# A graph layer on one core: the stages before and after the edge stage are rebuilt

**Profiler page.** The page is one execution under the profiler, slowest core; times in us unless marked ns, Lnnn a source line. Parts: engine busy times, 40 slices in busy tenths (PEclk is TensorE's granted clock), DMA queues, the critical chain, the costliest instruction groups (busy, mean ns, idle before and its releaser), DMA issues.

```text
span 1640.6 us, 30873 instructions
## 1 busy us (share of the span) xinstructions
PE 1423.5 (87%) x6471; PEld 1081.7 (66%) x6472; DVE 993.1 (61%) x2652; ACT 1022.0 (62%) x2832; POOL 1062.0 (65%) x1252
## 2 busy tenths in 40 slices
PE   2968888898889988889899999999956699999996
PEld 0757676677777776668787777777722467676664
DVE  3965667666666666577767777777787232323232
ACT  0767878777777887587878987887635222222221
POOL 5457777777777777577777777777556154545454
PEclk9986999888888998797978998888889799999998
DMA  8565555555555555355655555555422200000000
GB/s 237 168 208 132 150 146 148 145 144 144 144 144 144 146 149 150 93 161 151 167 148 154 167 159 160 159 158 157 121 90 71 61 19 19 19 19 19 17 22 19
DMA packets 130540, 198.01 MB, mean 121 GB/s; under 512 B 23114, under 2 KB 103118, under 8 KB 130478
## 3 DMA queue, kind: packets, MB, share of 16 engines
q0 software_dynamic: 40384, 113.43, 25.8%
q1 hardware_dynamic: 60174, 56.97, 11.1%
q10 hardware_dynamic: 29952, 27.28, 6.7%
HBM read 171.50 MB, written 26.90 MB: 121 GB/s over the span
## 4 chain that ended last, share of the span: by engine, by line
PE 68%; DMA 13%; DVE 9%; issue 6%; DVEq 1%; POOL 1%; ACT 0%; SPq 0%; POOLq 0%; ACTq 0%
PE bank L953 22%; PE bank L1124 10%; DMA work<-table,idx 10%; PE bank L1133 9%; PE bank L943 8%; PE bank L1039 4%; DVE acc L1293 3%; PE bank L974 3%; PE bank L889 3%; PE bank L1011 3%; DMA acc<-in_x_dram 2%; PE bank L964 2%; PE bank L979 1%; DVE work L1425 1%; PE bank L882 1%
## 5 line engine op out<-in xcount | busy, mean ns | idle before, releaser
L589 POOL DMA_INDIRECT work<-table,idx x832 | 787.3, 946 | 291.3 <-issue 283.3
L953 PE MATMUL bank<-work 128*128 128x264 f32 x1664 | 504.0, 451 | 104.1 <-DVE acc L1293 99.3
L953 PEld LDWEIGHTS bank<-work 128*128 128x128 f32 x1664 | 313.4, 211 | 239.4 <-issue 112.5
L1293 DVE TENSOR_TENSOR acc<-acc,bank 128x264 f32 x832 | 356.8, 429 | 46.2 <-DVE acc L1293 6.2
L943 PEld LDWEIGHTS bank<-aa,work 128*128 128x128 f32 x1664 | 250.3, 216 | 25.4 <-issue 6.5
L710 ACT ACTIVATE work<-iota_f,dl 128x128 f32<-128x128 f32 x832 | 263.4, 388 | 4.5 <-issue 4.5
L1283 DVE TENSOR_TENSOR work<-work,bank 128x1024 f32<-128x1024 f32 x208 | 251.0, 1207 | 1.8 <-ACT bank L730 1.8
L943 PE MATMUL bank<-aa,work 128*128 x1664 | 226.7, 270 | 4.8 <-ACT work L723 4.8
L848 ACT ACTIVATE work<-bank,work 128x512 f32<-128x512 f32 (+1 forms) x104 | 68.9, 662 | 252.0 <-PE bank L1124 251.5
L1305 DVE TENSOR_TENSOR work<-work,bank 128x32 f32<-128x32 f32 x208 | 38.8, 186 | 240.5 <-PE bank L943 133.6
L728 ACT ACTIVATE work<-work 128x32 f32<-128x32 f32 x208 | 47.3, 227 | 219.1 <-DVE work L1311 218.6
(11 more groups left out here) (213 smaller groups left out, 1661.5 us busy)
## 6 DMA issues: line engine op xcount, KB each, us to landing
work<-dst_rows ACTq DMA_DIRECT2D x208, 128.0 KB, 3.1
work<-table,idx POOLq DMA_INDIRECT x832, 2.9
table<-work SPq DMA_DIRECT2D x6, 1056.0 KB, 4.7
xn_d<-acc SPq DMA_DIRECT2D x6, 1024.0 KB, 7.3
work<-xn_d SPq DMA_DIRECT2D x24, 256.0 KB
work<-in_x_dram SPq DMA_DIRECT2D x24, 256.0 KB
xa_d<-work SPq DMA_DIRECT2D x24, 256.0 KB
work<-xa_d SPq DMA_DIRECT2D x24, 256.0 KB, 2.7
```

The costliest lines, as they stand in the source:

```text
L589: pool.indirect_dma_start(out=gath[:, j, :], out_offset=None, in_=table[:, :], in_offset=bass.IndirectOffsetOnAxis(ap=idx[:, j:j + 1], axi ...
L953: last = pe.matmul(bank[SUMS[t]][:, 0:ROW], oh[j % 4][:, t, :], gath[:, 4 * (j % 4) + t, :], start=True, stop=True)
L1293: dve.tensor_add(sums, sums, bank[SUMS[t]][:, 0:ROW]).then_inc(added[t], 1)
```

**Starting point.**

| what | us |
|---|---|
| time, median of 3 runs (lowest to highest) | 1635.47 (1633.87 to 1638.59) |
| the profiled execution's own time | 1642.36 |
| its span | 1640.6 |
| preamble, to the first gather of the edge stage | 0 to about 112 |
| edge stage | about 112 to 1195 |
| x1 stage | about 1195 to 1266 |
| router and load of the picked weights | about 1266 to 1285 |
| expert stage and its end | 1285 to 1641 |

**Computes.**

```python
xn = _layernorm(x, axis=-1)                       # x: 6250 x 256
# graph attention, 8 heads, 100000 edges sorted by dst
h = (xn @ W).reshape(N, HEADS, F_HEAD)
a_src, a_dst = einsum('nhf,hf->nh', h, att_src), einsum('nhf,hf->nh', h, att_dst)
e = leaky_relu(a_src[src] + a_dst[dst], 0.2)
e_exp = exp(e - segment_max(e, dst)[dst])
gat = segment_sum((e_exp / segment_sum(e_exp, dst)[dst])[:, :, None] * h[src], dst) + bias
# linear attention over xn: q, k through elu + 1, v, then wo
x = x + gat + mix(xn)
# expert layer on y = layernorm(x)
w = softmax(mean(y, axis=tokens) @ Wr + br)       # the same experts for every token
w = softmax(w * scale); top_w, top_i = top_k(w, 2); top_w = softmax(top_w)
z = sum over the 2 experts of top_w[e] * (gelu(y @ W1[e] + b1[e]) @ W2[e] + b2[e])
out = x + layernorm(z + y, gamma, beta)
```

**Patch.** The preamble no longer makes a second, unturned copy of each normalized tile and no second copy out of PSUM: one VectorE operation per tile normalizes in place, TensorE turns that tile in pairs, ScalarE copies the pair once into xT, and the projection reads xT. x comes in nine loads instead of four, the first of four tiles, with the projection's weights right behind it; the columns for the attention scores are made by matmuls; the edge bookkeeping is put between the tiles. The powers (1/sqrt) on GpSimd stand ahead of its copies. The first eight gathers of the edge stage stand ahead of the wait for the score shift.

In the edge stage the attention's result plus x is written into xT instead of going through HBM. The x1 stage works in groups of up to four tiles. The router's mean is one matmul per tile with the tile's 1/sqrt as a one-column operand, and needs no normalized rows; from group 7 on the transposes stand behind all means and the router's first matmuls. The picked weights are loaded per expert, W1 in halves, and TensorE waits for each half alone. In the expert stage each tile of a group has its own PSUM bank (four instead of two), GpSimd keeps three operations a tile instead of five, and gamma, beta and the last sum are folded into two VectorE operations.

```diff
...
+LOADS = [(4 * g, 4) for g in range(4)] + [(16 + 8 * g, 8) for g in range(4)] + [(NT - 1, 1)]
+HB = (2, 3, 5, 6)
+QUADS = NT // 4
 FJ = HIDDEN // P
 EJ = TOPK * FJ
+GROUPS = [(0, 2)] + [(2 + 4 * g, 4) for g in range(11)] + [(46, 2), (48, 1)]
+NG = len(GROUPS)
+MEAN, RSTD = D, D + 1
+AHEAD, YS, EARLY = 3, 6, 8
+PAIRS_OF = [[(t + k) // 2 for k in range(0, w, 2)] for t, w in GROUPS]
...
+            load_x(0)
+            sp.dma_start(wg[:, :, 0:D], gW.rearrange("(c p) f -> p c f", p=P)).then_inc(wg_in, 16)
+            with nc.allow_non_contiguous_dma(reason="256 numbers"):
+                for k, w in enumerate((g_as, g_ad)):
+                    sp.dma_start(attc[:, k, :], w.rearrange("(m h) f -> (h f) m", m=C)).then_inc(att_in, 16)
+            load_x(1)
+            load_x(2)
             with nc.allow_non_contiguous_dma(reason="the last destination of each edge tile"):
                 sp.dma_start(ld_i, dst[0:WHOLE * P].rearrange("(t e) -> e t", e=P)[P - 1:P, :]).then_inc(ld, 16)
...
+            load_x(3)
+            load_x(4)
...
+            picks = []
             for e in range(TOPK):
+                sp.wait_ge(picked, e + 1)
                 pick = bass.ds(sp.value_load(sel_i[0:1, e:e + 1], min_val=0, max_val=EXPERTS - 1), 1)
...
+                picks.append(pick)
+                for k in range(2):
+                    cols = slice(k * HIDDEN // 2, (k + 1) * HIDDEN // 2)
+                    sp.dma_start(w1s[:, e, :, cols], W1[pick, :, cols].rearrange("a (c p) f -> p (a c) f", p=P)).then_inc(w1_in[e][k], 16)
...
+            def store_xn(g):
+                w = min(8, NT - 8 * g)
+                sp.wait_ge(xn_made, 8 * g + w)
+                if g >= 3:
+                    sp.wait_ge(xn_stored[g % 3], 16 * (g // 3))
+                sp.dma_start(rows_of(xn_d, 8 * g, w), accx[:, 8 * g:8 * g + w, :]).then_inc(xn_stored[g % 3], 16)
+            def store_table(g):
+                w = min(4, NT - 4 * g)
+                sp.wait_ge(ht_out, 4 * g + w)
+                if g >= 2:
+                    sp.wait_ge(stored[g % 2], 16 * (g // 2))
+                sp.dma_start(rows_of(table, 4 * g, w), ht[:, 4 * (g % 4):4 * (g % 4) + w, 0:ROW]).then_inc(stored[g % 2], 16)
+            for g in range(6):
+                store_xn(g)
+                store_table(2 * g)
+                store_table(2 * g + 1)
+            store_xn(6)
             sp.wait_ge(dlb_made, 1)
             sp.dma_start(dst_rows.rearrange("(c p) e -> p c e", p=P), dlb).then_inc(dst_rows_out, 16)
+            store_table(QUADS)
...
+            def deviation(g):
+                t, w = LOADS[g]
+                pool.wait_ge(stat, 3 * g + 3)
+                pool.tensor_tensor(rstd[:, t:t + w], mv[:, t:t + w, 1], half[:, 0:w], ALU.pow).then_inc(rstd_made, 1)
+            deviation(0)
...
+            pool.wait_ge(aa_kept, QUADS + 1)
+            gathers(0, range(2))
+            pool.wait_ge(shift_dve, 8)
+            general = pool.value_load(flag[0:1, 0:1], min_val=0, max_val=1)
+            with pool.If(general):
+                exact_maxima_pool(pool)
+            pool.sem_inc(sm_ready, 1)
+            gathers(0, range(2, 4))
...
-                pool.tensor_tensor(mv3[:, 1:2], mv3[:, 1:2], half[:, 0:1], ALU.pow).then_inc(rstd3_made, 1)
-                pool.wait_ge(zn_made, i + 1)
-                pool.tensor_mul(zt[q], zt[q], gam[:]).then_inc(zg_made, 1)
-                pool.wait_ge(zg_made, 2 * i + 1)
-                pool.tensor_add(zt[q], zt[q], bet[:]).then_inc(zg_made, 1)
-                pool.wait_ge(zg_made, 2 * i + 2)
-                pool.wait_ge(out_stored[q], 16 * u + 16)
-                pool.tensor_add(ot[q], zt[q], accv[:, bass.ds(i, 1), 0:D].rearrange("p a f -> p (a f)")).then_inc(out_made, 1)
...
+            def fill(i, k):
                 pool.wait_ge(yb_made, i + 1)
...
+                pool.tensor_add(yb[k], yb[k], b2w).then_inc(yb_full, 1)
+                x1 = accv[:, bass.ds(i, 1), 0:D].rearrange("p a f -> p (a f)")
+                pool.tensor_add(x1, x1, bet[:]).then_inc(xb_made, 1)
+            def deviation3(i, k):
                 pool.wait_ge(z_dve, 3 * i + 3)
...
+                pool.tensor_tensor(mv3[k % 2][:, 1:2], mv3[k % 2][:, 1:2], half[:, 0:1], ALU.pow).then_inc(rstd3_made, 1)
...
+            def keep_turned(r):
+                w = 2 if r < PAIRS else 1
+                act.wait_ge(xn_turned, r + 1)
+                act.copy(xTv[:, :, 2 * P * r:2 * P * r + w * P],
+                         bank[r % 2][:].rearrange("p (c n) -> p c n", c=C)[:, :, 0:w * P]).then_inc(xT_kept, 1)
+            def h_out(i):
                 act.wait_ge(h_made, i + 1)
...
+                if i >= 16:
+                    act.wait_ge(stored[i // 4 % 2], 16 * (i // 8 - 1))
+                    act.wait_ge(aa_kept, i // 4 - 3)
+                act.copy(ht[:, i % 16, :], bank[HB[i % 4]][:, 0:HW]).then_inc(ht_out, 1)
...
+            def normalize(g):
+                t0, w = GROUPS[g]
+                act.wait_ge(ab_made, g + 1)
+                if g >= YS:
+                    act.wait_ge(y_turned, PAIRS_OF[g - YS][-1] + 1)
                 for t in range(w):
...
+                    x1 = accv[:, t0 + t, 0:D]
+                    last = act.activation(ys[g % YS][:, t, :], x1, ACT.Identity, bias=nb[g][:, t:t + 1], scale=accv[:, t0 + t, RSTD:RSTD + 1])
                 last.then_inc(y_made, 1)
...
+            def route_exp(k, sl):
                 act.wait_ge(route_dve, EXPS[k])
                 act.activation(rt[:, sl], rt[:, sl], ACT.Exp).then_inc(route_act, 1)
...
+            def evacuate(g):
+                for r in PAIRS_OF[g]:
+                    y_evac(r)
+            normalize(0)
+            normalize(1)
+            for g in range(2, NG - 1):
+                normalize(g)
+                if g - 2 < EARLY - 1:
+                    evacuate(g - 2)
+            route_exp(0, slice(16, 24))
+            evacuate(EARLY - 1)
+            normalize(NG - 1)
+            route_exp(1, slice(40, 48))
+            for g in range(EARLY, NG - 3):
...
+            def turn(r):
+                w = 2 if r < PAIRS else 1
+                pe.wait_ge(xn_made, 2 * r + w)
+                if r >= 2:
+                    pe.wait_ge(xT_kept, r - 1)
                 for c in range(C):
...
+                    for t in range(w):
+                        last = pe.transpose(bank[r % 2][:, c * D + t * P:c * D + t * P + P], accx[:, 2 * r + t, c * P:c * P + P], ident[:])
+                last.then_inc(xn_turned, 1)
...
+            def project(i):
+                pe.wait_ge(xT_kept, i // 2 + 1)
+                if i >= 4:
+                    pe.wait_ge(ht_out, i - 3)
                 for c in range(C):
...
+                    last = pe.matmul(bank[HB[i % 4]][:, 0:HW], xTv[:, c, i * P:i * P + P], wg[:, c, :], start=(c == 0), stop=(c == C - 1))
...
+            for r in range(PAIRS + 1):
+                project(2 * r)
+                if 2 * r + 1 < NT:
+                    project(2 * r + 1)
+                if r + 2 <= PAIRS:
+                    turn(r + 2)
+                if r == 5:
+                    count_blocks()
+                if r == 9:
+                    sum_moved()
+                if r == 21:
+                    turn_rows(1)
+                if r == 22:
...
+            def mean(g):
+                t0, w = GROUPS[g]
+                k = LAST if t0 + w == NT else P
+                pe.wait_ge(rstd2_made, g + 1)
                 for t in range(w):
...
+                    last = pe.matmul(bank[2][0:1, 0:D + 1], accv[0:k, t0 + t, RSTD:RSTD + 1], accv[0:k, t0 + t, 0:D + 1], start=(g + t == 0), stop=(g == NG - 1))
+                last.then_inc(mean_made, 1)
+            def turn_y(g):
+                t0, w = GROUPS[g]
+                pe.wait_ge(y_made, g + 1)
+                for r in PAIRS_OF[g]:
+                    if r >= 2:
+                        pe.wait_ge(y_out, r - 1)
+                    for c in range(C):
+                        for t in range(min(2, w)):
+                            last = pe.transpose(bank[6 + r % 2][:, c * D + t * P:c * D + t * P + P], ys[g % YS][:, 2 * r - t0 + t, c * P:c * P + P], ident[:])
+                    last.then_inc(y_turned, 1)
...
+            for g in range(EARLY - 1, NG):
+                turn_y(g)
...
+                    if j % 2 == 0:
+                        pe.wait_ge(w1_in[e][j // 2], 16)
...
-                        last = pe.matmul(bank[4 + t % 2][:, 0:D], hT[:, k, t * P:t * P + P], w2s[:, k, :], start=(k == 0), stop=(k == EJ - 1))
+                        last = pe.matmul(bank[4 + t][0:min(P, n - t * P), 0:D], hT[:, k, t * P:min(t * P + P, n)], w2s[:, k, :], start=(k == 0), stop=(k == EJ - 1))
...
+            def statistics(g):
+                t, w = LOADS[g]
                 then = linker(stat, 3 * g)
-                settle(dve)
-                for j in range(width):
-                    last = dve.bn_stats(stats[:, j, :], tile_of(8 * g + j))
```

(154 more changed lines are left out.)

657 lines of the change are left out of this document (244 added, 413 removed).

**Effect.** Faster: a run takes 3.7% less time than it did.

The changed kernel takes 1578.54 us (median of 4 runs, 1574.23 to 1581.88), the kernel before, on the same chip, 1637.03 us (median of 4). The ratio is 0.9628, with a 95% interval of 0.9599 to 0.9657: faster by 3.4 to 4.0%. The profiled execution took 1574.23 us, with a span of 1572.4 us.

What follows compares the result with a forecast made beforehand. The prediction took the kernel to be held, outside the edge stage, at three places where one stage waits for another: 28 (preamble) + 22 (x1 stage and router) + 8 (experts) = 58 us, giving 1577 us, range 1560 to 1595.

Steps and rivals of the forecast that it cites:

- Preamble, counted as 28 us: Preamble: projection starts near 15 us and ends near 76, early gathers some 4 us later; 32 us gained, counted as 28.
- The discount from 32 to 28 us: Preamble: 32 us counted as 28, since loads and stores overlap in one queue already 72 to 89% busy in parts.
- x1 stage, counted as 16 us (71 to 55): x1 stage: VectorE bounds it; fewer factor operations and wider groups bring 71 us to about 55.
- Router, counted as 7 us: Router: mean not waiting for the last turned tile, TensorE starting on W1's first half; about 12 us instead of 19.
- Expert stage, counted as 8 us: Expert stage: TensorE's 12 groups of 27.5 us stay; the end comes 8 us sooner.
- four banks and a shorter chain: End of the expert stage: these two together were claimed to bring the end 8 us sooner.
- Edge stage, forecast within 3 us: Edge stage, over 1000 us: stays within 3 us, as the transfers it loses are on no wait seen.
- The slower way that was feared: Edge stage: TensorE granted less clock after denser work; 6% longer there would give 1641 us; chance of slower 0.02.

**Why the prediction was right in its sum, and where two of its terms missed.**

The forecast was 1577 us from a sum of 58 us, with the gain outside the edge stage, which is over 1000 us long and lies between the preamble (normalizing x, projecting it, storing the table) and the x1 stage (dividing, statistics and mean). Measured: 1578.54 us, with 59.2 us in the four stages before and after the edge stage and 58.5 us between the medians. That the sum held so closely is luck in part: two of its terms missed in opposite directions, by 4.5 and 5.4 us.

**The main cause.** Most of the gain, 23.5 + 21.4 us, is the earlier start of the edge stage (first sum at 101.8 us instead of 125.3) and the shorter x1 stage (49.6 us instead of 71.0). The first is largely the arrival of x: with 32 of the 49 tiles again in one load behind all weights, and all else of the change kept, 14.9 of the 23.5 us came back. The kernel before also made VectorE wait for the whole of x, until 40.65 us, ahead of its first tile; no run puts that wait back. Of the other 8.6 us no run isolates the cause; the two traces show that the first gather comes 5.2 us after the last projection (85.3 to 90.5 us) instead of 13.3 us (102.1 to 115.4), since it no longer waits for the score shift. The second is VectorE's time per tile: from its first statistics to its last operation it needs 43.1 us for the 49 tiles instead of 60.7.

**Preamble, counted as 28 us, measured 23.5.** That TensorE would project from near 15 us was right (11.9 us). The step that failed was that it then runs without a gap and ends near 76 us; it ended at 85.3. The change put the turning of the gathered edge rows into TensorE's list ahead of the last projections, and the rows were only there at 74.3 us, after GpSimd's 14 gathers, so TensorE idled 6.9 us, and its granted clock was 0.69 from 74 to 85 us, after 1.00 up to there. With that turning moved behind the last projection, the projections ended at 77.7 us, the first gather came at 83.8 us, 31.6 us earlier than before, where the prediction had 32 ahead of its discount, and the edge stage's first sum came 4.8 us earlier. The step was readable from the diff: an engine that runs its list in order must not have an operand of a slow chain in the middle of it. The discount from 32 to 28 us was for loads and stores in one busy queue. The DMA engines were indeed busy all of 20 to 60 us (shares of 1.00 and 1.08), but TensorE was too; the 28 came near for another reason than the one given. The start of the first gather before was 115.4 us and not the 112 that was read from a semaphore row.

**x1 stage, counted as 16 us (71 to 55), measured 21.4.** That VectorE bounds it was right: it was busy 44.0 of the 45 us from 1163 to 1208. The term was too small because the prediction counted fewer operations and wider groups only. With the VectorE operations of before put back (pairs, operands in SBUF, two more copies), the stage took 59.5 us: 9.9 us came back. Groups of two alone cost 4.2 us. The other 11.5 us lie between the kernel before and that variant and were not in this term. They are read from two traces, and no run undid one of them alone. VectorE's part took 60.7 us before and 53.2 us with the same operations in the new form, 7.5 us less; of this, idle time of 0.18 us a pair between statistics and aggregation, and of 0.23 us at each turn of the loop, made 6.4 us between 1202 and 1258. The first stands in written-out code too and goes, as far as the traces tell, with an instruction that only raised a semaphore and was left out; the second goes with the loop. The mean no longer waits for the last turned rows: it comes 0.6 us behind VectorE's last operation instead of 3.6. And the stage's first statistics come 5.7 us after its start instead of 6.6, with no read from HBM ahead of them. That is 7.5 + 3.0 + 0.9 = 11.4 of the 11.5 us. (The prediction booked the mean's wait under the router; by its own rows it lies in the 71 us.)

**What the prediction did not see at all** is what VectorE's small operations wait for. With the denominators in SBUF, as before, the epsilon added there by a tensor_scalar, and groups of four kept, the x1 stage took 58.9 us, 9.3 us more: adding epsilon to four numbers took 1342 ns instead of 162, because it ended only with GpSimd's 2.3 us addition, and GpSimd's power took 1877 ns instead of 1018. The Trainium skill ("SBUF — State Buffer", section "SBUF: two separate sides") describes this as an exclusive lock on a shared pair of ports, and the ends of the instructions, 0.04 us apart, agree. Wider groups make GpSimd's instructions longer and so this wait dearer: in pairs the same operation took 417 ns. With the operands in SBUF, going from pairs to fours and dropping the two copies gained only 0.6 us together (59.5 to 58.9); with them in PSUM, going from pairs to fours alone gained 4.2 us, to 49.6. The place of the operand and the form of the operation changed together, and no run parts them. Nor is the wait all gone: in the changed kernel the next operation, on four numbers with both inputs in SBUF, still takes 572 ns and ends with GpSimd's addition.

**Router, counted as 7 us, measured 6.1.** As forecast, TensorE turns the tiles that were put behind while VectorE makes the picks. From the first load of a picked expert's weights to the first expert matmul it was 5.2 us (1219.96 to 1225.12) instead of 10.1 (1275.08 to 1285.13), with the wait for each half of W1 alone; from the mean to that load 7.5 us instead of 8.7. No run takes the halves alone.

**Expert stage, counted as 8 us, measured 8.2.** The size was right, but "four banks and a shorter chain" named one cause too many. With two PSUM banks for the expert sums and the shorter chain the stage took 341.5 us, no longer than the changed kernel's 343.0. At the end, successive tiles stood about 6.0 us apart before and stand 3.5 us apart now, which is what the matmuls of one tile take (13.88 us for four), so the chain no longer trails TensorE: the last store is issued 3.1 us behind TensorE's last matmul instead of 11.7.

**Edge stage, forecast within 3 us.** It can't be judged that finely. It took 1070.1 us before and 1061.1 us after in the two profiles, and from 1055.1 to 1069.3 us in the changed kernel and its six variants, all with the same edge code. The slower way that was feared, a lower granted clock in the edge stage, didn't come: it was 0.87 before and 0.88 after.

**What to carry to other kernels.**

When stages follow one another, ask of each hand-over what the next stage's first instruction waits for, and bring only that forward; here the order and size of the loads moved 15 us, and the place of one piece of work in an engine's list 5 us. Work that depends on a slow chain belongs behind the work that doesn't, on every engine that runs in order. Where VectorE and GpSimd run side by side, look at tiny VectorE operations with long durations: here they showed the wait for GpSimd's instruction and not their own work, and the form with an operand in PSUM was free of it.

**What the runs showed of the hardware.**

A VectorE instruction on four numbers a partition took 162 ns as a tensor_tensor with one operand in PSUM and 1342 ns as a tensor_scalar in SBUF beside a 2.35 us GpSimd instruction, and a scalar_tensor_tensor with both inputs in SBUF took 572 ns beside one; the wait is shown as busy time, not as idle time, so the page counts it as work. In the other direction GpSimd's power on four numbers went from 1018 to 1877 ns when VectorE's scaling had both inputs in SBUF. In the x1 stage of the kernel before a turn of the software loop cost VectorE 0.23 us, and an instruction that only raises a semaphore, between two dependent operations, 0.15 to 0.18 us, where the wait alone left 0.03. And the edge stage, with the same code and data, took anything from 1055 to 1069 us between kernels that share it, 1.3% of it, the shortest at a granted clock of 0.89 and the longest at 0.87, so that a change of a few us elsewhere is read from its own stage and not from the whole.
